# A message-passing kernel: the first two groups gather unprojected rows, into a ring of four buffers

**Trace summary.** How to read it: one execution, slowest core, us unless ns; L and a number is a source line. 1 busy time by engine, 2 the same in 40 slices (tenths; PEclk the granted TensorE clock), 3 DMA queues, 4 the chain that set the end, 5 groups by cost and what they waited for, 6 DMA issues and landing times.

```text
span 2190.1 us, 33612 instructions
## 1 busy us (share of the span) xinstructions
PE 1650.7 (75%) x10651; PEld 1372.2 (63%) x10651; DVE 1315.3 (60%) x2125; ACT 535.0 (24%) x672; POOL 1601.9 (73%) x1699
## 2 busy tenths in 40 slices
PE   5988988888888888888856675675766766676676
PEld 4766767676676776667745565565555655555565
DVE  6877876766666666566643434455455555455567
ACT  4332322222222222222222222222222221222222
POOL 6777777777777777777757777777777777777774
PEclk8999999999899899989978778888787787877787
DMA  7332322223223222223322222222222222222221
GB/s 217 93 99 78 90 77 80 76 69 81 75 68 82 75 69 80 79 70 84 82 55 61 61 61 61 60 64 66 59 65 64 62 65 65 60 65 65 65 64 51
DMA packets 155368, 162.20 MB, mean 74 GB/s; under 512 B 61459, under 2 KB 126663, under 8 KB 155167
## 3 DMA queue, kind: packets, MB, share of 16 engines
q0 software_dynamic: 53824, 109.19, 19.0%
q1 hardware_dynamic: 70591, 36.79, 6.0%
q10 hardware_dynamic: 30880, 15.28, 2.4%
HBM read 142.33 MB, written 18.76 MB: 74 GB/s over the span
## 4 chain that ended last, share of the span: by engine, by line
POOL 54%; issue 28%; DVE 7%; DMA 6%; PE 2%; DVEq 1%; POOLq 1%; ACT 1%; ACTq 0%; SPq 0%
POOL gx L839 32%; POOL gx L757 22%; DMA gx<-x_table,ids 5%; DVE mid L1893 2%; DVEq L1854 1%; DVE mid L1895 1%; DVE dot L1890 1%; DVE mid L1898 1%; DVE mid L1886 1%; DVE prod L1884 1%; POOLq L145 0%; DMA x_table<-mid 0%; DMA x1n<-in_x_t 0%; PE ps L1245 0%; PE ps L1277 0%
## 5 line engine op out<-in xcount | busy, mean ns | idle before, releaser
L839 POOL DMA_INDIRECT gx<-src_table,ids x831 | 790.6, 951 | 273.4 <-issue 265.1
L757 POOL DMA_INDIRECT gx<-x_table,ids x831 | 791.0, 952 | 271.8 <-issue 248.7
L1277 PE MATMUL ps<-onehot,mid 128*128 128x128 f32 x3324 | 395.6, 278 | 2.3 <-DVE acc L1858 1.4
L1277 PEld LDWEIGHTS ps<-onehot,mid 128*128 128x128 f32 x3324 | 388.3, 195 | 8.7 <-issue 5.7
L2165 DVE TENSOR_TENSOR mid<-ps,gx 128x1024 f32<-128x1024 f32 x103 | 126.1, 1224 | 362.7 <-DMA gx<-src_table,ids 361.3
L1503 PEld LDWEIGHTS ps<-bwin,onehot_t 128*128 128x128 f32 x1648 | 298.2, 280 | 58.4 <-issue 58.4
L1490 PE MATMUL ps<-rel_in,ones_bf 1*128 1x512 bf16 x208 | 77.9, 461 | 333.1 <-DMA rel_in<-rel_d 289.2
L1503 PE MATMUL ps<-bwin,onehot_t 128*128 128x128 f32 x1648 | 324.7, 377 | 0.0
L1245 PEld LDWEIGHTS ps<-w,hid 128*128 128x128 f32 x1664 | 249.9, 233 | 41.6 <-ACT hid L950 38.6
L1245 PE MATMUL ps<-w,hid 128*128 128x128 f32 x1664 | 257.7, 320 | 19.6 <-ACT hid L950 19.5
L1884 DVE TENSOR_TENSOR prod<-gx,ps 128x768 f32<-128x768 f32 (+1 forms) x105 | 99.2, 944 | 280.7 <-DMA gx<-x_table,ids 280.7
(11 more groups left out here) (235 smaller groups left out, 1635.9 us busy)
## 6 DMA issues: line engine op xcount, KB each, us to landing
gx<-x_table,ids POOLq DMA_INDIRECT x831, 2.6
gx<-src_table,ids POOLq DMA_INDIRECT x831, 2.6
emb_in<-emb_d SPq DMA_DIRECT2D x208, 48.0 KB
bwin<-dst_table SPq DMA_DIRECT2D x104, 62.5 KB
emb_d<-onehot_t SPq DMA_DIRECT2D x39, 128.0 KB, 2.7
ids<-in_ids SPq DMA_DIRECT2D x208, 8.0 KB
x_table<-mid ACTq DMA_DIRECT2D x13, 256.0 KB, 3.9
emb_in<-emb_d SPq DMA_DIRECT2D x104, 32.0 KB
```

Of the source, the lines that this page charges most:

```text
L757: pool.indirect_dma_start(out=gx[s][:, t, :], out_offset=None, in_=x_table, in_offset=bass.IndirectOffsetOnAxis(ap=ids[s][:, t:t + 1], axi ...
L839: pool.indirect_dma_start(out=gx[s][:, t, :], out_offset=None, in_=src_table, in_offset=bass.IndirectOffsetOnAxis(ap=ids[s][:, t:t + 1], a ...
L1277: mm = pe.matmul(outs[c], mid[s][:, t, c * F:c * F + F], onehot[s][:, t, :], start=(t == 0), stop=(t == stop - 1))
```

**Starting point.**

| what | value |
|---|---|
| time, median of 3 runs (lowest to highest) | 2190.42 us (2189.94 to 2196.75) |
| the profiled execution: time, span | 2191.93 us, 2190.1 us |
| TensorE busy, instructions | 1650.7 us (75%), 10651 |
| VectorE busy | 1315.3 us (60%) |
| ScalarE busy | 535.0 us (24%) |
| GpSimd busy | 1601.9 us (73%) |
| gathers of layer 0 (L757): count, busy, idle before | 831, 791.0 us, 271.8 us |
| gathers of layer 1 (L839): count, busy, idle before | 831, 790.6 us, 273.4 us |
| chain that ended last, share of the span | GpSimd 54%, issue 28%, VectorE 7%, DMA 6% |

**Reference program.**

```python
# layer 0
xs = s @ W_up0 / 32 ** 0.5                      # s, v: parts of each node's 128 features
xv = einsum('nmc,mk->nkc', v, W_up1) / 32 ** 0.5
h = silu(emb @ mlp_w0 + mlp_b0)                 # emb: radial embedding of the edge's length
h = silu(h @ mlp_w1 + mlp_b1)
w = (h @ mlp_w2 + mlp_b2).reshape(-1, 4, 32)
ss, vv = xs[senders], xv[senders]               # the gather
mid_s, mid_v = products of w, ss, vv and the unit edge vector Y1
msg = segment_sum(mid, receivers); out = msg @ W_out / ...
x = layernorm(x + out)
# layer 1
msgs = relu(concat(x[src], x[dst], edge_attr) @ mW1 + mb1) @ mW2 + mb2
agg = segment_sum(msgs, dst) / count
x = layernorm(x + layernorm(upd(x, agg) + x))
```

**Change tried.** The first two groups gather rows of the unprojected x instead of the table. TensorE transposes each half group, VectorE copies the transposed rows to SBUF, TensorE multiplies them with a second copy of the block-diagonal weight, whose rows are ordered for the unsorted features, and ScalarE scales the result back into the same buffer. From group 2 on the table is read, after a wait for its stores. Groups 0 to 11 use four gather buffers in turn: the two of before and two in space that held row data of the edges at the start; from group 12 on there are the two of before. The loads of weights that GpSimd issued are issued by SyncE; the scaling of the output weight moves from GpSimd to VectorE in group 3; the first loads of indices move from SyncE to ScalarE's queue. ScalarE's wait for constants now stands ahead of its first embedding and no longer ahead of its first copy. Some semaphores are merged.

```diff
+RING, RING_GROUPS, RAW = 4, 12, 2
+RAW_TURNS, RAW_OUTS = (0, 1, 3, 5), (2, 4, 6, 7)
...
+        ring = [gx[0][:], gx[1][:]] + [
+            x1T[:, k * GROUP:(k + 1) * GROUP].rearrange("p (t f) -> p t f", f=F)
+            for k in range(2)]
+        w_raw = dot[:].rearrange("p t k -> p (t k)")[:, 0:F]
+        raw_t = [flat(onehot[1])[:, k * 512:k * 512 + 512] for k in range(2)]
...
+        def landed(n, s, r):
+            if isinstance(n, int) and n < RING_GROUPS:
+                k = n % RING
+                return (gathered_ring[k - 2] if k >= 2 else gathered[k]), 128 * (n // RING) + 128
+            return gathered[s], 128 * r + (128 - RING_LATE)
...
@@ SyncE
-            for k in range(2):
-                sp.dma_start(ids[k][:], a["ids"][k * P:k * P + P, :]).then_inc(ids_loaded[k], 16)
+            sp.wait_ge(cleared, 6)
+            load(w_raw[0:32, 0:32], a["w_up0"])
+            for c in range(3):
+                load(w_raw[32 + c:P:3, 32 + 32 * c:64 + 32 * c], a["w_up1"])
+            for h in range(2):
+                rows = slice(h * HID, h * HID + HID)
+                load(w1[rows, rows], a["mlp_w1"])
+                load(w2[rows, h, :], a["mlp_w2"])
+                load(b0[rows, :], a["mlp_b0"].unsqueeze(1))
+                load(b1[rows, :], a["mlp_b1"].unsqueeze(1))
             sp.dma_start(rhat[:, 0:UNIT_T, :], a["evec"][:, 0:UNIT_T, :]).then_inc(evec_in, 16)
             sp.dma_start(dcol_i, a["dst_col"]).then_inc(dcol_in, 16)
...
+            load(w_out[0:64, 0, 0:32], a["w_out0"])
...
+            sp.wait_ge(w0_split, 5)
+            for b, (_, k) in enumerate(combos):
+                sp.dma_start(w0_all[2 * NB * b:2 * NB * b + 2 * NB, :],
+                             w0_part[:, k, :]).then_inc(w0_placed, 16)
...
                 if live(n - 2, NG):
-                    sp.wait_ge(gathered[s], 128 * r)
+                    sp.wait_ge(*landed(n - 2, s, r - 1))
@@ GpSimd (its weight loads and the scaling of w_out are gone)
-            for s in range(4):
-                pool.wait_ge(xt_stored[s], 16 * last(NC, 4, s))
             def gather(n, s, r):
+                if isinstance(n, int) and n == 2:
+                    pool.wait_ge(rel_ready, 1)
+                if isinstance(n, int) and n == RAW:
+                    for k in range(4):
+                        pool.wait_ge(xt_stored[k], 16 * last(NC, 4, k))
                 pool.wait_ge(ids_loaded[s], 16 * r + 16)
-                if live(n - 2, NG):
+                if isinstance(n, int) and n < RING_GROUPS + 2:
+                    if n >= RING:
+                        pool.wait_ge(mid_ready, n - RING + 1)
+                else:
                     pool.wait_ge(mid_ready, n - 1)
                     hold(pool)
+                table = a["x_rows"] if isinstance(n, int) and n < RAW else x_table
+                rows, (rows_in, _) = rows_of(n, s), landed(n, s, r)
...
-            run_steps(pool, NG, 0, 2, gather, peel=2)
+            run_steps(pool, NG, 0, RING_GROUPS + 2, gather, peel=2)
@@ ScalarE
+            for j in range(2 * RAW):
+                act.wait_ge(xt_mm, NC + RAW_OUTS[j] + 1)
+                act.activation(ring[j // 2][:, j % 2 * 4:j % 2 * 4 + 4, :],
+                               quad(ps[:, 4 + j % 2, :]), ACT.Copy,
+                               scale=1.0 / MUL ** 0.5).then_inc(xt_staged, 1)
@@ TensorE
+            def turn_raw(j):
+                pe.wait_ge(*landed(j // 2, j // 2, 0))
+                for q in range(4):
+                    mm = pe.transpose(ps[:, 2 + j % 2, q * P:q * P + P],
+                                      ring[j // 2][:, j % 2 * 4 + q, :], ident[:])
+                mm.then_inc(xt_mm, 1)
+
+            def project_raw(j):
+                pe.wait_ge(raw_turned, j + 1)
...
+                for q in range(4):
+                    mm = pe.matmul(ps[:, 4 + j % 2, q * F:q * F + F],
+                                   raw_t[j % 2][:, q * P:q * P + P], w_raw, start=True, stop=True)
+                mm.then_inc(xt_mm, 1)
+
+            pe.wait_ge(weights_in, 16 * N_WEIGHTS)
+            pe.wait_ge(xt_staged, NC)
+            pe.wait_ge(emb_sqd, EMB_AHEAD)
+            turn_raw(0)
+            for j in range(2 * RAW):
+                if j + 1 < 2 * RAW:
+                    turn_raw(j + 1)
+                project_raw(j)
@@ VectorE
             split(0)
+            turn_copy(0)
+            turn_copy(1)
             dve.memset(acc[:, 1, NP // 2:NP], 0.0).then_inc(acc_cleared, 1)
+            turn_copy(2)
+            turn_copy(3)
...
-                            dve.wait_ge(gathered[s], 128 * r + 128)
+                            dve.wait_ge(*landed(n, s, r))
+                            if isinstance(n, int) and n < RAW:
+                                dve.wait_ge(xt_staged, NC + 2 * n + 2)
+                            if isinstance(n, int) and n == 0:
+                                for k in range(4):
+                                    dve.wait_ge(xt_stored[k], 16 * last(NC, 4, k))
```

More of the change, by code:

```diff
@@ L82 @@
 RANGE_BANK = 6
+RING, RING_GROUPS, RAW = 4, 12, 2
+RAW_TURNS, RAW_OUTS = (0, 1, 3, 5), (2, 4, 6, 7)
+RING_LATE = RING_GROUPS // RING * GROUP // TPG
 X_LOADS = ((0, 1), (1, 1), (2, 2), (4, 2), (6, 2), (8, 1), (9, 2), (11, 2))
@@ L332, in x_home, with rows_of @@
                 return x1n_flat[:, n * CHUNK:(n + count) * CHUNK]
-            return flat(gx[(n - 9) // 2])[:, cols]
+            return flat(hid[(n - 9) // 2])[:, cols]
+        ring = [gx[0][:], gx[1][:]] + [
[3 more added lines that the diff above has]
+        raw_t = [flat(onehot[1])[:, k * 512:k * 512 + 512] for k in range(2)]
+        def rows_of(n, s):
+            return ring[n % RING] if isinstance(n, int) and n < RING_GROUPS else gx[s]
         side_sum = flat(hrelu[0]).rearrange("p (c n) -> p c n", c=2)
@@ L426, in gnn_kernel @@
             sem("side_ready"), sem("side_kept"), sem("side_stored"))
-        range_step = sem("range_step")
-        iota_placed = sem("iota_placed")
+        raw_turned, gathered_ring = sem("raw_turned"), pair("gathered_ring")
         side2_cnt, side2_means, side2_zstep, side2_stored = (
@@ L465, in gnn_kernel @@
         ACT_TILES = 2
-        N_WEIGHTS, N_LATE, N_COMBOS = 12, 11, 8
+        N_WEIGHTS, N_LATE, N_COMBOS = 16, 11, 8
         combos = [(e, w) for e in range(3) for w in range(3)][:N_COMBOS]
@@ L501, in _, with load @@
                 load_x(k)
-            for k in range(2):
-                sp.dma_start(ids[k][:], a["ids"][k * P:k * P + P, :]).then_inc(ids_loaded[k], 16)
+            def load(dst, src):
+                sp.dma_start(dst, src).then_inc(weights_in, 16)
+            sp.wait_ge(cleared, 6)
[8 more added lines that the diff above has]
+                load(b1[rows, :], a["mlp_b1"].unsqueeze(1))
             sp.dma_start(rhat[:, 0:UNIT_T, :], a["evec"][:, 0:UNIT_T, :]).then_inc(evec_in, 16)
@@ L511, in store_emb @@
                                  emb_part[k % 2][part]).then_inc(emb_stored[k % 2], 16)
+            load(w_out[0:64, 0, 0:32], a["w_out0"])
+            load(w_out[64:128, 0, 32:64], a["w_out1"])
+            load(w_out[0:64, 1, 0:32], a["w_out1"])
+            load(w_out[64:128, 1, 32:64], a["w_out1"])
+            sp.wait_ge(w0_split, 5)
+            for b, (_, k) in enumerate(combos):
+                sp.dma_start(w0_all[2 * NB * b:2 * NB * b + 2 * NB, :],
+                             w0_part[:, k, :]).then_inc(w0_placed, 16)
             sp.wait_ge(bias_split, 5)
@@ L619, in _ @@
             for s in range(2):
-                sp.wait_ge(gathered[s], 128 * last(NG, 2, s) - s * 16 * HALF_T)
+                sp.wait_ge(gathered[s], 128 * last(NG, 2, s) - s * 16 * HALF_T - RING_LATE)
                 if s == 1:
@@ L715, in _ @@
                                    pool_consts, 1)
[L718 to L745, removed]
@@ L757, in gather @@
                     pool.indirect_dma_start(
-                        out=gx[s][:, t, :], out_offset=None, in_=x_table,
+                        out=rows[:, t, :], out_offset=None, in_=table,
                         in_offset=bass.IndirectOffsetOnAxis(ap=ids[s][:, t:t + 1], axis=0),
-                    ).then_inc(gathered_h if final and t >= HALF_T else gathered[s], 16)
-            run_steps(pool, NG, 0, 2, gather, peel=2)
+                    ).then_inc(gathered_h if final and t >= HALF_T else rows_in, 16)
+            run_steps(pool, NG, 0, RING_GROUPS + 2, gather, peel=2)
             pool.wait_ge(late_in, 64 + 16 * N_LATE)
@@ L857, in _ @@
         def _(act):
+            for k in range(2):
+                act.dma_start(ids[k][:], a["ids"][k * P:k * P + P, :]).then_inc(
+                    ids_loaded[k], 16)
             act.wait_ge(cleared, 1)
@@ L864, in _ @@
             act.copy(acc[:, 0, :], zero[:, 0:1].broadcast_to([P, NP])).then_inc(acc_cleared, 1)
-            act.wait_ge(consts, 1)
             def embed(k, s):
+                if k == 0:
+                    act.wait_ge(consts, 1)
```

(71 more changed lines are left out.)

**Forecast.** The prediction took GpSimd's back-to-back gathers to bound the kernel. Of at most 20 us won by sixteen early raw gathers, a later table and consumers catching up were to leave about 13 us: 2177.5 us, range 2171 to 2185.

**After the run.** About level: a run takes 0.32% less time than it did.

The changed kernel takes 2183.56 us (median of 9 runs, 2179.73 to 2185.70) against 2190.23 us for the kernel before (9 runs). The ratio is 0.9968, 95% interval [0.9956, 0.998]: about 7 us, inside the range given, but only a third of the 20 us that were to be won and half of the 13 us forecast. The profiled execution is the fastest of the nine (2179.73 us, span 2178.0 us), so differences of whole spans between the two traces overstate the gain.

A forecast was written before the change was run, and what follows sets the result against it.

The forecast's parts named there:

- gathers set the pace, and a shift passes through both layers: Whole kernel: GpSimd's gathers bind, about 10 us per group of eight; layer 2 follows at the same pace, so earlier start, earlier end.
- the table would come 2 to 4 us later: Start: raw gathers add up to 5 us of work to DMA engines 0.90 busy, so the table is stored 2 to 4 us later.
- Group 2 would then start where group 0 did.: Start: sixteen raw gathers, 20 us, run from about 7 to near 27 us, so 20 us is the most to be won.
- The work on the raw rows fits before the first layer starts.: Start: the work on the raw rows was to be done before the first layer; no size of its own given.
- hardly move: First messages: started at 47.83 us because of the gather, but only just after the weights' matmuls, so almost no shift.
- the catch-up in the ring: Groups before 14: VectorE, some 17 us behind the gathers, gets back about 13 us over twelve groups out of its waits.
- one wait of GpSimd near group 14: Where the ring is left: what VectorE has not caught up by then becomes a single GpSimd wait; no separate size given.
- the deduction for the consumers: First groups to group 14: late VectorE must catch up, so with the later table about 13 of the 20 us remain.
- The strongest rival named: Start: crowded DMA engines also delay embeddings and edges' columns, first messages 10 us later, about 2200 us; chance of slower 0.05.

**Why the direction was right and the size was half.**

The forecast was this: sixteen gathers of raw rows move into the start, so the next group starts 20 us earlier, where the first one did before; a later table and the consumers of the gathered rows take back 7 us, and 13 us remain.

**The main cause.** The sixteen raw gathers were issued by 29.17 us, but the next group (group 2, the first being group 0) could start only at 48.39 us, because its indices were loaded late: SyncE issued them at 41.31 us, in program order behind the loads of the first two groups' embeddings and right behind a 1.1 MB load. Group 2 so began 5.8 us earlier than before and not 20 us, and the kernel gained 7 us (ratio 0.9968 [0.9956, 0.998]). Just behind this lay a second limit. With the projection of the raw rows in front of it, TensorE's first layer started 6.3 us later and the first messages ended 7.2 us later than without it, and this held group 4, through its indices in the same queue or through the buffer that the first messages free. With the indices of groups 2 and 3 loaded early, nothing was gained over the changed kernel (2183.4 us); without the projection, nothing (2184.3 us); with both, 2176.7 us. With the indices of groups 2 to 5 early and all the work kept, the ratio was 0.9947 [0.9934, 0.9961], or 11.6 us under the kernel before; without the projection as well, 0.9907 [0.9893, 0.992], or 20.4 us. So these two things account for the 13 us that were missing. But the last kernel leaves out work that the change needs: the 20 us are a bound, and the most that was reached with all the work kept is 11.6 us.

**Right: gathers set the pace, and a shift passes through both layers.** In the changed kernel and in all six experiments the time moved with the start of group 14, the first that waits again for the group two before, to within some 2 us. It came 6.2 us earlier in the changed kernel (time 7.0 us less by the ratio), 7.6 us earlier with the indices of groups 2 and 3 early (7.0 us less), 5.2 us earlier without the projection (6.4 us less), 15.7 us earlier with both (16.2 us less), 11.6 us earlier with the indices of groups 2 to 5 early (11.6 us less), 18.1 us earlier with these and without the projection (20.4 us less), and 6.9 us later where every gather waits for the group two before (6.4 us more).

**Right: the table would come 2 to 4 us later.** Its last store was issued at 32.23 us instead of 29.31 us, 2.9 us later; over the six experiments it was 1.2 to 3.3 us later. The DMA engines were 0.97 busy from 20 to 33.6 us, 0.83 before. That this is the reason was not tested; ScalarE's waits of 2.25 and 3.12 us for earlier stores of the table fit it.

**Wrong step: "Group 2 would then start where group 0 did."** Only the table and the buffers were counted as what a gather waits for. The index load was in the diff's surroundings and in the trace before: it was issued there at 47.82 us, which did no harm because group 2 began at 54.16 us. An earlier start needed an earlier load, and the change left it in its place in SyncE's program. With the indices of groups 2 and 3 moved ahead (first issue at 33.62 us instead of 41.31 us), group 2 started at 36.93 us: of these 11.5 us, 7.7 us are the earlier issue, and the rest is less time from issue to start.

**Wrong step: "The work on the raw rows fits before the first layer starts."** It does not, and the first messages, which were to "hardly move", ended 7.3 us later. The last projection began at 40.33 us, while the first layer had started at 38.92 us before and started at 47.52 us after. Without that work it started at 41.21 us, so 6.3 us come with the projection and some 2.3 us remain with everything else that the start now carries. The work alone is the smaller part: its matmuls ended at 42.38 us, 1.2 us after 41.21 us, and then TensorE waited 5.33 us for a cause that stays open (see the last section).

**Right in size, but not what bound: the catch-up in the ring.** VectorE, late with the first messages, was to catch up with the gathers at 8.9 us per group, some 13 us over twelve groups, and the rest was to become one wait of GpSimd near group 14. With the indices of groups 2 and 3 early, messages ended at 60.9 us for group 0 and 163.85 us for group 12, 8.6 us per group. In the changed kernel GpSimd waited only 0.6 us for messages between 54 and 174 us, because the index loads had held it back first. With the indices of groups 2 to 5 early and all the work kept, it waited 5.5 us for messages, but 4.7 us of that stood at group 4, the first that needs a buffer of the ring back, and 0.8 us at group 14. So the deduction for the consumers was near, in another place; the index loads had none. That the time fell inside the stated range of 2171 to 2185 us is luck in this sense: the range was wide enough for a limit that the forecast did not have.

**The strongest rival named, a slower kernel because crowded DMA engines delay the first messages by 10 us,** was near in the delay and not in its cause. They ended 7.3 us later; without the projection they ended at 52.43 us, as before (52.38 us), though the DMA engines were 1.00 busy from 20 to 33.6 us there. The delay did not make the kernel slower because the ring of four buffers lets GpSimd run ahead of the messages; with the waits of two buffers put back, the same kernel took 2198.2 us, 0.29% slower than before.

**What to carry to other kernels.**

When a producer is made to start earlier, list everything that it waits for, down to the small loads, and see where each stands in its issuing engine's program: an 8 KB load that was harmless at 47.82 us was worth some 12 us of standing still once its reader could start at 36 us. If taking away one suspect changes nothing, take away two together before acquitting either: here the early indices of two groups and the missing projection each gave nothing alone, and both gave some 7 us by the medians and 9 by the ratios. A deeper buffer and an earlier start belong together; the raw gathers with the waits of two buffers were 6 us slower than the kernel before.

**What was not expected of the hardware.**

The sizes of the two loads (KB each, median us to landing):

```profile
rhat<-in_evec SPq DMA_DIRECT2D x1, 1092.0 KB, 6.8
...
ids<-in_ids SPq DMA_DIRECT2D x206, 8.0 KB, 1.6
```

The 8 KB load let its reader start 2.1 us after issue where 384 KB of stores had just been issued ahead of it on the same queue, and 7.08 us after issue when it followed a 1.1 MB load by 0.88 us (8.0 us in the kernel without the projection, 0.91 us behind it). The Trainium skill, "DMA: Bandwidth & Descriptors", section "Two DMAs through the same engine are not ordered", says that descriptors within one queue of a DMA engine start in order; the two long times fit this, and they do not prove it. How much of the 7.08 us is the queue and how much the load on the engines as a whole was not separated.

Between the last projection and the first layer TensorE waited 5.33 us for nothing that the profile shows. In its program only waits for loads issued before 38 us, a load of a flag and a branch over the code of the general case stand there. The Trainium skill, "Runtime: NRT & Kernel Launch", section "Instruction fetch mechanics", says that a taken branch out of the prefetched window has to fetch its target first. That fits, but no run here took the branch away. The trace does not show when the embeddings of group 0 landed; in the kernel without the projection the first layer started 5.98 us after their load was issued, and by that, an estimate, they were there at 40.8 us. The same wait stood in the other three kernels that keep the projection (7.04, 6.26 and 6.62 us), and in all four TensorE went on 7.1 to 7.8 us after the issue of the 1.1 MB load, about when that load landed. So this load may lengthen the wait too; no run moved it, and this part of the first layer's delay stays open.
